# A gated delta-rule block on eight cores: every engine's order written anew for the steady pair, the first four pairs and the last four

## What was changed

All five lists are written anew, for a round in the steady part (`slot`), for the rounds in which the pipeline fills (`head`) and for those in which it empties (`tail`). Before, `head` held only items 0 and 1, and the early rounds ran the same `slot` with the items that do not exist left out; the rounds of `slot` now begin later (on TensorE and VectorE with round 4 instead of 1), end one earlier (12 instead of 14 is the last on all engines but SyncE, where it is 13), and what lies around them is written out in `head` and `tail`. The drain's steps stand inside `tail`. Waits that stood between steps moved into the steps. The statistics of the layer norms are a function of their own. The instructions and their operands are the same ones; the feed-forward weights and x are now loaded from within `tail`, x before the weights.

```diff
-        def slots(slot, first=0):
+        def slots(slot, first, last):
...
-            for m in range(first, ITEMS // HALVES - 1):
-                slot(*(item(HALVES * m - back) for back in (0, -1, 2, 1, 4, 3, 6, 5, 7)))
...
+            for m in range(first, last):
+                slot(*(Item(HALVES * m - back) for back in (0, -1, 2, 1, 4, 3, 6, 5, 7)))
...
         def _(sp):
...
+            def load_gate_up():
+
+                sp.wait_ge(S["silu_done"], 7 * KH)
+                sp.dma_start(wgu_t, w_gu).then_inc(S["in_ffn"], 16)
+
+            def load_down():
+
+                sp.wait_ge(S["silu_done"], 7 * KH)
+                sp.dma_start(wd_t, w_down).then_inc(S["in_ffn"], 16)
+
+            def load_x_again():
+
+                sp.wait_ge(S["pu_done"], (KH - 1) * NC)
+                sp.dma_start(xt, x[1]).then_inc(S["in_x1_again"], 16)
...
             head()
-            slots(slot, 2)
+            slots(slot, 5, 14)
             tail()
...
         def _(dve):
...
+            def statistics(src, first, chunks):
+                count = len(chunks)
+                for i, c in enumerate(chunks):
+                    dve.bn_stats(stats[:, first + i, :], src[:, c, :]).then_inc(S["ln_stats"], 1)
+                dve.wait_ge(S["ln_stats"], 2 * first + count)
+                for i in range(count):
+                    dve.bn_aggr(mean_var[:, first + i, :], stats[:, first + i, :]).then_inc(S["ln_stats"], 1)
...
             def head():
...
                 silu(i1, 1)
                 tap(i1, 8)
                 systems(i0, 0)
-                dve.wait_ge(S["exp_ready"], 2)
-                dve.wait_ge(S["beta_ready"], 2)
                 rest_scalars(i0)
-                for e in range(1, 4):
+                for e in range(1, 3):
                     systems(i0, e)
-                for e in range(9, 11):
-                    tap(i1, e)
+                tap(i1, 9)
+                systems(i0, 3)
+                tap(i1, 10)
                 silu(i1, 0)
...
         def _(pe):
...
             def slot(p, f, p1, f1, p2, f2, p3, f3, f4):
...
-                if p2 is not None:
-                    w_rows(p2, 1)
-                if f2 is not None:
-                    make32(f2)
-                if f1 is not None:
-                    v_rows(f1, 0)
-                if p2 is not None:
-                    state_product(p2, 1)
-                if f1 is not None:
-                    v_rows(f1, 1)
-                if f3 is not None:
-                    project_out(f3, 1)
-                if p2 is not None:
-                    key_product(p2, 2)
-                if f2 is not None:
-                    join32(f2)
-                if p is not None:
-                    project(p, 0, 0)
...
+                k_rows(p)
+                z_row(f2, 0)
+                key_product(f2, 0)
+                z_row(f2, 1)
+                v_rows(p, 0)
+                query_product(f2, 0)
+                w_rows(f2, 0)
+                join16(p1)
+                v_rows(p, 1)
+                make32(p1)
+                state_product(f2, 0)
+                z_row(f2, 2)
+                key_product(f2, 1)
+                output_product(f2, 0)
+                join32(p1)
+                w_rows(f2, 1)
+                for e in range(0, 2):
+                    project(f, 0, e)
+                query_product(f2, 1)
+                state_product(f2, 1)
...
             def head():
...
+                for e in range(0, 2):
+                    v_rows(i1, e)
+                for e in range(0, 2):
+                    project(i2, 0, e)
+                for e in range(0, 2):
+                    project(i2, 1, e)
+                for e in range(0, 2):
+                    project(i2, 2, e)
+                for e in range(0, 2):
+                    project(i2, 3, e)
+                k_rows(i2)
+                gram(i2, 0)
+                join16(i0)
+                v_rows(i2, 0)
+                make32(i0)
+                v_rows(i2, 1)
+                join32(i0)
...
             def tail():
...
                 project_out(i31, 0)
                 output_product(i31, 3)
+                project_out(i31, 1)
                 to_value_channels(i31, 2)
-                for e in range(1, 3):
-                    project_out(i31, e)
+                project_out(i31, 2)
                 to_value_channels(i31, 3)
                 project_out(i31, 3)
...
             head()
-            slots(slot, 1)
+            slots(slot, 4, 13)
             tail()
```

More of the change, by code:

```diff
@@ new lines, in slot @@
+                key_norms(f1)
+                gated(f3, 2)
+                first_columns(p)
+                mask_rows(p)
+                norm(f3, 2)
+                scaled(f3, 2)
+                gated(f3, 3)
+                norm(f3, 3)
+                scaled(f3, 3)
+                save_tail(p)
+                mask_state(p2)
+                start_solver(p)
+                key_norms(p)
+                first_columns(f)
+                query_scalars(f1)
+                gates(f2, 0)
+                mask_rows(f)
@@ L1350, in head @@
                 v_rows(i1, 1, 2, 4)
+                decay(i2, 0, 0, 2)
+                decay(i2, 0, 2, 4)
+                for e in range(0, 2):
+                    raw_rows(i2, e)
+                for e in range(1, 3):
+                    first_tap(i2, e)
+                raw_rows(i2, 2)
+                tanh(i2, 1)
+                raw_rows(i2, 3)
+                first_tap(i2, 3)
+                k_rows(i2)
+                k_square(i2, 0)
+                tanh(i2, 2)
+                k_square(i2, 1)
@@ new lines, in head @@
+                k_products(i2)
+                for e in range(2, 4):
+                    k_square(i2, e)
+                decay(i2, 1, 0, 2)
+                decay(i2, 1, 2, 4)
+                tanh(i2, 3)
+                v_rows(i2, 0, 0, 2)
+                v_rows(i2, 0, 2, 4)
+                joined32(i0)
+                v_rows(i2, 1, 0, 2)
+                v_rows(i2, 1, 2, 4)
+                for e in range(0, 2):
+                    diagonal64(i0, e)
+                raw_rows(i3, 0)
+                first_tap(i3, 0)
@@ new lines, in head @@
+                joined128(i0)
+                tanh(i3, 2)
+                k_products(i3)
+                rest_values(i0, 0)
+                k_rows(i3)
+                for e in range(0, 4):
+                    k_square(i3, e)
+                decay(i3, 1, 2, 4)
+                q_square(i3, 0)
+                tanh(i3, 3)
+                for e in range(1, 4):
+                    q_square(i3, e)
+                rest_values(i0, 1)
+                joined32(i1)
+                v_rows(i3, 0, 0, 2)
@@ new lines, in head @@
+                for e in range(0, 2):
+                    o_square(i1, 1, e)
+                coupling32(i2)
+                for e in range(0, 2):
+                    diagonal64(i2, e)
+                raw_rows(i5, 0)
+                first_tap(i5, 0)
+                values(i1, 2)
+                decay(i5, 0, 0, 2)
+                raw_rows(i5, 1)
+                rest_values(i1, 2)
+                first_tap(i5, 1)
+                decayed_q(i1, 2)
+                gates(i1, 1)
+                decay(i5, 0, 2, 4)
@@ new lines, in head @@
+                first_tap(i5, 2)
+                tanh(i5, 0)
+                for e in range(0, 2):
+                    joined64(i2, e)
+                raw_rows(i5, 2)
+                tanh(i5, 1)
+                o_square(i1, 2, 0)
+                couplings64(i2)
+                values(i1, 3)
+                flush(i1, 0)
+                raw_rows(i5, 3)
+                first_tap(i5, 3)
+                decayed_q(i1, 3)
+                joined128(i2)
+                tanh(i5, 2)
+                k_products(i5)
@@ new lines, in head @@
+                rest_values(i2, 0)
+                k_rows(i5)
+                decay(i5, 1, 0, 2)
+                o_square(i1, 2, 1)
+                for e in range(0, 4):
+                    k_square(i5, e)
+                decay(i5, 1, 2, 4)
+                for e in range(0, 3):
+                    q_square(i5, e)
+                tanh(i5, 3)
+                rest_values(i2, 1)
+                q_square(i5, 3)
+                joined32(i3)
+                flush(i1, 1)
+                v_rows(i5, 0, 0, 2)
@@ new lines, in head @@
+                v_rows(i5, 0, 2, 4)
+                v_rows(i5, 1, 0, 2)
+                v_rows(i5, 1, 2, 4)
+                rest_values(i2, 2)
+                diagonal64(i3, 0)
+                for e in range(0, 2):
+                    o_square(i1, 3, e)
+                raw_rows(i6, 0)
+                decay(i6, 0, 0, 2)
+                coupling32(i3)
+                raw_rows(i6, 1)
+                for e in range(0, 2):
+                    joined64(i3, e)
+                diagonal64(i3, 1)
@@ new lines, in head @@
+                tanh(i6, 2)
+                k_square(i6, 0)
```

(118 more changed lines are left out.)

3430 lines of the change are left out of this document (2314 added, 1116 removed).

## What the kernel has to compute

```python
def block(x, ...):                       # x: 4 x 1024 x 256
    h = layernorm(x) * (1 + ca) + sa
    qkv = silu(causal_conv1d(h @ W_qkv)) # 16 key heads, 32 value heads, all of 128
    q, k = l2norm(q) / sqrt(128), l2norm(k)
    beta, g = sigmoid(h @ W_b), -exp(A_log) * softplus(h @ W_a + dt_bias)
    for t in range(S):                   # gated delta rule, a 128 x 128 state per value head
        state = state * exp(g[t])
        delta = beta[t] * (v[t] - k[t] @ state)
        state = state + outer(k[t], delta)
        o[t] = q[t] @ state
    x = x + ga * ((rmsnorm(o) * gamma * sigmoid(h @ W_z)) @ W_out)
    h = layernorm(x) * (1 + cb) + sb
    return x + gb * ((silu(h @ W_gate) * (h @ W_up)) @ W_down)
```

## Where the time went without the edit

| | |
|---|---|
| time, median of 3 runs | 986.42 us (985.06 to 991.81) |
| the profiled execution: span of the slowest core | 974.8 us (cores 961.2 to 974.8) |
| mean granted TensorE clock of that core | 0.978 |
| PE busy | 915.6 us (94%) |
| DVE busy | 816.9 us (84%) |
| ACT busy | 749.6 us (77%) |
| POOL busy | 384.3 us (39%) |
| the chain that ended last | PE 75%, DVE 8%, issue 6%, ACT 6%, DMA 3%, POOL 1% |

### Profiler output for the unedited kernel

How to read it: one execution, slowest core, us unless ns; L and a number is a source line. 1 busy time by engine, 2 the same in 40 slices (tenths; PEclk the granted TensorE clock), 3 DMA queues, 4 the chain that set the end, 5 groups by cost and what they waited for, 6 DMA issues and landing times.

```text
span 974.8 us, 33102 instructions; the slowest of 8 cores (961.2 to 974.8 us)
## 1 busy us (share of the span) xinstructions
PE 915.6 (94%) x10804; PEld 679.1 (70%) x10804; DVE 816.9 (84%) x2420; ACT 749.6 (77%) x2372; POOL 384.3 (39%) x636
## 2 busy tenths in 40 slices
PE   5867989999999999999999999999999999998898
PEld 4544667776677777777777777677777777676687
DVE  4687989999899999999999999799989899884352
ACT  2666878898878888888989888788888898865420
POOL 2121234444344535354444444343534452524400
PEclk9867999999999999999999999999999999999999
DMA  5123232323223141423232323224132322223200
GB/s 167 49 60 91 64 84 64 87 63 87 45 68 88 41 110 43 103 53 86 65 85 65 87 66 88 45 40 116 40 106 50 84 62 49 58 29 102 88 0 22
DMA packets 185176, 68.20 MB, mean 70 GB/s; under 512 B 172816, under 2 KB 173328, under 8 KB 184752
## 3 DMA queue, kind: packets, MB, share of 16 engines
q1 hardware_dynamic: 183712, 65.31, 28.1%
q10 hardware_dynamic: 1296, 0.79, 0.3%
HBM read 54.79 MB, written 7.08 MB: 63 GB/s over the span
## 4 chain that ended last, share of the span: by engine, by line
PE 75%; DVE 8%; issue 6%; ACT 6%; DMA 3%; POOL 1%; SPq 0%; DVEq 0%; ACTq 0%; POOLq 0%
PE pb L2269 17%; PE x_ L2445 6%; PE v_ L2327 5%; PE y L2343 5%; PE x_ L2420 5%; PE x_ L2457 4%; PE pb L2292 4%; PE pb L2315 3%; PE q_ L2465 3%; PE j_ L2409 3%; PE q_ L2430 2%; PE j_ L2401 2%; PE j_ L2367 2%; PE j_ L2356 2%; DVE cv_th L1496 2%
## 5 line engine op out<-in xcount | busy, mean ns | idle before, releaser
L1496 DVE SCALAR_TENSOR_TENSOR cv_th<-raw,conv_par,cv_th 128x512 f32<-128x512 f32 x336 | 249.4, 747 | 23.0 <-ACT cv_th L832 21.6
L2269 PE MATMUL pb<-ht,wa 128*128 128x512 f32 (+1 forms) x512 | 241.9, 576 | 3.7 <-ACT vs L878 2.5
L1568 DVE TENSOR_TENSOR tinv<-tinv,solve_tmp 64x15 f32<-64x15 f32 (+7 forms) x480 | 115.2, 240 | 6.3
L2269 PEld LDWEIGHTS pb<-ht,wa 128*128 128x128 f32 x512 | 90.5, 198 | 41.4 <-issue 34.8
L1565 DVE TENSOR_TENSOR solve_tmp<-blocks,tinv 64x15 f32<-64x15 f32 (+7 forms) x480 | 111.3, 232 | 6.4
L933 ACT ACTIVATE us_end<-x_,sca 128x128 f32<-128x128 f32 x224 | 70.7, 371 | 44.2 <-PE x_ L2445 42.8
L828 ACT ACTIVATE raw<-pb 128x512 f32<-128x512 f32 x112 | 66.4, 592 | 29.5 <-PE pb L2269 28.7
L588 POOL TENSOR_TENSOR gt<-ob,sg 128x256 f32<-128x256 f32 x64 | 47.8, 746 | 103.9 <-PE v_ L2338 101.6
L840 ACT ACTIVATE dec<-gm,table 128x128 f32<-128x128 f32 x256 | 86.7, 402 | 2.5 <-POOL gm L540 1.4
L832 ACT ACTIVATE cv_th<-pb,conv_par 128x512 f32<-128x512 f32 x112 | 87.3, 779 | 0.5
L594 POOL TENSOR_SCALAR ssq<-ssq 128x2 f32<-128x2 f32 x64 | 26.2, 410 | 148.7 <-ACT squares_o L945 147.8
(11 more groups left out here) (196 smaller groups left out, 2048.8 us busy)
## 6 DMA issues: line engine op xcount, KB each, us to landing
wa<-w_qkv SPq DMA_DIRECT2D x32, 512.0 KB, 5.3
gm<-g_scratch SPq DMA_DIRECT2D x32, 512.0 KB, 4.5
wc<-w_c SPq DMA_DIRECT2D x16, 512.0 KB, 3.9
l_scratch<-lt SPq DMA_DIRECT2D x128, 32.0 KB, 1.7
t16t<-t_scratch SPq DMA_DIRECT2D x32, 128.0 KB, 2.4
minv<-turned SPq DMA_DIRECT2D x128, 32.0 KB, 2.0
blocks<-l_scratch SPq DMA_DIRECT2D x64, 32.0 KB, 2.1
t_scratch<-tinv SPq DMA_DIRECT2D x64, 32.0 KB, 1.9
```

Of the source, the lines that this page charges most:

```text
L1496: dve.scalar_tensor_tensor(out=cv[:, i, :], in0=raw[:, i, TAIL - j:TAIL - j + TOK], scalar=conv_par[:, a.k, i, j:j + 1], in1=cv[:, i, :], ...
L1568: step = dve.tensor_tensor(rest, rest, prod, ALU.add)
L2269: last = mm(PB[i % 2][:, 0:tokens.stop - tokens.start], wa[a.p][:, k, i * P:(i + 1) * P], ht[a.half][:, k, tokens], start=(k == 0), stop=( ...
```

## A guess before measuring

The prediction took TensorE to bound the kernel where most of the new order acts. Gains of 2 us in the steady pairs, 6 in the fill and 2 in the drain summed to 10 us, so 976 us, range 964 to 989.

## On the chip

Slower: a run takes 2.7% more time than it did.

| | before | after |
|---|---|---|
| time, median | 991.46 us (5 runs, 985.06 to 997.43) | 1014.4 us (5 runs, 1010.78 to 1020.09) |
| profiled execution: span of the slowest core | 974.8 us | 1009.2 us |
| the same, mean of the eight cores | 968.7 us | 992.7 us |
| TensorE clock by core, profiled execution | 0.975 to 0.987 | 0.936 to 0.981 |

The ratio is 1.0271, with an interval of 1.0161 to 1.038: the change makes the kernel slower, by 2.7% (1.6 to 3.8%). The kernel before was at 986.42 us over the three runs that the prediction had; two more runs bring its median to 991.46 us. Some executions were disturbed on one die; the ratios leave those out, while the medians here are over all, so a ratio isn't quite the quotient of two medians.

What follows compares the result with a forecast made beforehand.

Steps and rivals of the forecast that it cites:

- The middle, 2 us forecast as a gain: Steady pairs: fewer short waits hidden in TensorE's busy time, about 0.2 us net a pair, 2 us over nine pairs.
- The fill, 6 us forecast as a gain: Where the pipeline fills, 25 to 100 us: a third of TensorE's 19.6 idle us won back, 6 us.
- and nothing for the clock: In the fill: no gain was counted from TensorE's granted clock, which stood at 0.86, 0.66 and 0.80 there.
- The drain, 2 us forecast as a gain: At 875 to 925 us, TensorE idles 5.5 us; the last four pairs' new order may give 2 us back.
- The rival, 990 us: In nine pairs, a product too close behind its producer or a late memory round trip costs 1.5 us each, 13 us.

## Review

### Why the prediction was wrong

The prediction was 976 us with a range of 964 to 989. The kernel took 1014.4 us, 2.7% more than before (ratio 1.0271, 1.0161 to 1.038): the wrong side, and outside the range.

The main cause is the clock granted to TensorE, at both ends of the kernel, and waits are the smaller part. In the profiled executions TensorE does the same matmuls in 927.5 us a core instead of 912.4, and idles 65.2 us instead of 56.4: 15.1 and 8.8 of the 24.0 us by which the mean span grew (968.7 to 992.7). Its shortfall from full clock, one minus the granted clock summed over the span, went from 18.4 to 41.3 us. Other executions give about the same shares: over the twelve of the kernel before and the two of the change that the ratios use, the shortfall is 29.0 and 52.9 us a core and the mean span 975.1 and 999.8; across the cores of the kernel before a microsecond of shortfall goes with 0.69 us of span, so that 23.9 us more are worth some 16.6 of 24.7 us, and 8 us are left for the rest. That slope is a correlation over cores.

Both ends were also rebuilt one at a time, with a joint between the two orders that costs 4 to 8 us of its own. With the last four pairs and the drain alone in the new order the ratio was 1.0189 (1.0094 to 1.0284), and with only them put back in the changed kernel its end took 245.8 us, as before (245.4). With only the new first four pairs the ratio was 1.0089 (1.0036 to 1.0141), no more than the joint alone may cost, so what the fill costs rests on the profile: 10.0 us more, of which TensorE's busy time has 9.6 and its idle time 0.4.

**The middle, 2 us forecast as a gain.** The short waits inside the busy time did shrink, and by more than forecast: an undisturbed pair takes 51.0 to 51.2 us, before 51.9, and of eight groups of `w_rows` matmuls in a pair one took longer than 0.45 us where three had. But some pairs have a gap, one of 2.9 us in a pair of 55.7, and the eight middle pairs together took 3.0 us more than before (2.0 on cores that did not stand at 0.81), as TensorE idled 10.0 us in them instead of 4.8. The reading of one clean pair, busy for 51.81 of 52.00 us, said nothing of the pairs that are not clean.

**The fill, 6 us forecast as a gain, "and nothing for the clock".** This is the step that failed most. The prediction took back a third of 19.6 idle microseconds between 25 and 100 us. The idle time hardly went (19.4 to 18.7 us, the mean of the cores), and the words on the clock had it as a term that can only be zero or better. It was the term that decided: the shortfall of the first 150 us rose from 16.9 to 24.9 us, and the fill took 10.0 us longer. Core 1 had been at full clock from 94 us on; it now had 17.0 us more at 1.2 GHz, the lower level, behind that, and cores 2 and 3 ran on at 0.81 to 254 us. TensorE did not wait longer in the fill as a whole, so it isn't more waiting that lowered the clock there; which wait that now lies elsewhere did it, no run shows. With 32 matmuls of zeros in the waits the shortfall of the first 150 us came back down to 16.9 us and the kernel stayed slow (1.0297, 1.0096 to 1.0498), but these matmuls kept TensorE busy for 12.0 to 14.3 us in the fill and four cores stood at 0.81, so that run does not part the clock from the work.

**The drain, 2 us forecast as a gain.** It lost 11.0 us. A part of 4 to 7 us comes from something that the prediction did not weigh, though the diff names it: the loads of x and of the feed-forward weights moved ahead of the last item's 16x16 blocks on SyncE's queue. On one core the blocks landed after 6.65 us instead of 2.0, TensorE waited 3.8 us, and its clock was then 0.50 for 10.2 us. With only these loads moved in the kernel before, the end grew by 7.2 us and lost 6.4 us to the clock instead of 1.0; with them moved back in the changed kernel it shrank by 4.2 us. These are stretches of one profiled execution each; in the time of the whole kernel neither run is settled (1.0153, 0.9828 to 1.0479, and 1.0235, 0.9955 to 1.0515). The rest, 4 to 7 us, is in the other lists' new order there; VectorE's does not seem to be it, since with its last pairs in the old order (and the loads late) the end took 251.3 us against 252.2 with the loads late alone. TensorE's, ScalarE's and GpSimd's were not taken apart.

**The rival, 990 us.** It named a product too close behind its producer, "or a round trip through memory too late", in each of nine pairs. Both halves happened in part. In the eight middle pairs TensorE's waits for VectorE, ScalarE and GpSimd came to 4.0 us instead of 1.2, half a microsecond a pair and not 1.5; and a round trip came too late once, in the last item. There the price was larger than the wait: with the loads moved in the kernel before, a wait of 4.7 us was followed by 13.7 us at 0.50.

**What stays open.** Why a core gets the 0.81 level. It came on pairs of neighbouring cores, from 47 us on at the earliest, and ended at 210 to 214, 253 to 257 or 316 us. In the profiled executions 6 of 32 cores had it in the four kernels with the old fill (none in the kernel before, two with only the loads moved, where nothing in the fill had changed), and 30 of 48 in the six kernels with the new fill. Over all executions the share of cores with a mean clock below 0.965 is 0.46 to 0.66 with the old fill and 0.64 to 0.81 with the new. So the new fill seems to make it more frequent, and no run here made it come or go by itself. That the profile of the kernel before has none of it is in part luck, and makes the comparison of the two profiled executions larger by some 4 us (19.7 us on the six cores without it, 24.0 on all).

### What to carry to other kernels

A kernel whose TensorE is 94% busy can still pay for a wait twice, as the wait and as the clock behind it; when a pipeline's ends are rewritten, count what the clock row shows just behind each wait, and give that term a sign of either kind. When a large load moves in a queue, look for the small round trips that now stand behind it, above all the last one, which has nothing to hide it. To see whether a loss is clock or waits, compare TensorE's busy and idle time part by part: the same matmuls with more busy time are clock, more idle time is waits. And to judge a new order, measure all pairs, not the cleanest: here the cleanest got 0.8 us faster and the eight together 3.0 us slower.

### What the hardware showed that was not expected

- **A third clock.** Cores 2 and 3 of the changed kernel stood at a granted 0.81 from about 47 to 254 us, with stretches at 0.50 up to 150 us. From 150 to 250 us TensorE was busy on them for 100.00 of 100 us. The level lies between the 1.00 (2.4 GHz) and the 0.50 (1.2 GHz) that the same cores show elsewhere; cores 0 and 1 of the same die were at 1.00 from 150 to 250 us. With the last pairs put back in the old order all eight had it. It ended while TensorE stayed busy (at 1.00 from 255 us on). The Trainium skill, page "TensorE: Matmul & The Clock Gate", section "Seeing it yourself", states a third state at 13/16 of the clock, set by a peak-current limit, that takes a whole die. The level agrees (0.81 in the rows); its reach does not, since here two cores of a die had it and two had not, and the measurement decides.
- **The loss without that level.** On the six cores of the change without the 0.81 level, the three stretches were still 6.2, 2.0 and 11.5 us longer than before, 19.7 of the 24.0.
- **Fillers.** 32 matmuls of zeros took the shortfall of the first 150 us from 24.9 to 16.9 us and no time off the kernel: in the fill they kept TensorE busy for 12.0 to 14.3 us and its idle time from 25 to 100 us shrank by 5.4.
- **A queue behind a large load.** Small blocks took 4.4 to 6.65 us over seven cores (7.77 us on one core of the kernel before with its loads early) where 2.0 is the median, with the DMA engines 98% busy on the core with 6.65.
